# Second attention with four row groups for its scores, V between the rotations, one set of norm statistics; zeroing, sums and weight rows moved

## Chip, cores and metric

The kernel runs on one core of one Trainium2 chip. The metric is the device time of one execution in microseconds (us), and lower is better. The core has five engines that run side by side and wait for each other by semaphores: PE (TensorE, matmul), DVE (VectorE), ACT (ScalarE), POOL (GpSimd) and SP (SyncE, which only issues DMAs here).

## The reference, cut to what matters

The program is a small vision tower: 32 images, 17 tokens each (544 tokens), width 256, four blocks of attention and feed-forward, each with a layer norm ahead and a residual sum behind. The change touches the second block's mixture of eight experts, the whole third block, and the start of the fourth. In the reference's words, cut:

```python
h = h + _L1_ffn_ref(_layernorm(h), ...)          # 8 experts, all computed, top 2 weighted
h = h + _L2_attn_ref(_layernorm(h), ...)         # "second attention" below; norms its input again
h = h + _L2_ffn_ref(_layernorm(h), ...)          # 4 experts, hidden width 1408, top 2 weighted
h = h + _L3_attn_ref(_layernorm(h), ...)

def _L2_attn_ref(x, ...):
    residual = x
    mu, var = mean(x), mean((x - mu) ** 2)
    h = (x - mu) * rsqrt(var + 1e-5) * ln_scale + ln_bias
    c_q, c_kv = h @ w_down_q.T, h @ w_down_kv.T                  # 128 wide
    q, k, v = heads(c_q @ w_up_q.T), heads(c_kv @ w_up_k.T), heads(c_kv @ w_up_v.T)   # 16 heads of 64
    q, k = rotate(q), rotate(k)                                  # even and odd halves, cos and sin
    out = softmax(q @ k.T / 8) @ v
    return out @ w_out.T + residual
```

So the second attention's input is normed twice, once by the block and once inside. Each image attends only to its own 17 tokens.

## The kernel before, in words

Tokens lie in 5 tiles of 7 images (119 rows; the last has 4 images, 68 rows). The program of each engine is written out by hand in one order, and semaphores set who waits for whom; nothing is scheduled by a planner. Every matmul goes through `mm` (line 447), so all matmuls have that line; transposes on PE have their own. A matmul of float32 operands leaves two records in the profile, one of float32r operands one.

**First expert stage** (lines 693 to 733). 64 chunks `C` of hidden width, eight for each expert. PE runs `up1(C)`, then `down1(C-3)`. ACT applies bias and relu (1277, 1278) and rounds the weights of chunk `C+6` (1256); POOL subtracts to get the low part (1041); DVE splits the hidden values (1717). The gate weights are worked out on DVE at `C` 1 and 2 (`weights1`), and at `C` 4 and 5 PE transposes them behind `up1` (`weight_row`, 662) after a wait for `moe_rw`. At the end of each expert `collect` weighs the two halves of the sum in PSUM (1474) and adds them to the running sum (1478), half 0 first with both operations, then half 1. The next expert's first `down1` waits for the weighing of each half (`moe_acc`).

**Norms** (1422 to 1445). `norm_stats` gives mean and variance of each tile, POOL raises the variance to -1/2 (986), and `norm` writes the normed tiles (1444). Ahead of the second attention this runs twice, `n2` from `h` to `xn` and then `n2b` from `xn` to `yn`; PE transposes `yn`.

**Second attention** (736 to 823, 1286 to 1343, 1734 to 1800, 1045 to 1069). PE projects q and k in eight steps of four matmuls, each of which fills four of the eight PSUM banks; DVE multiplies them by cos and sin (1755), and POOL takes differences and sums (1051, 1053). V comes after the last step (765), with ACT copying it out (1295). Then comes a loop of 20 units, four heads of one tile each. A head's 64 components are spread so that one 128-row tile holds 32 components of each of four heads. For `scores2` ACT first writes a copy of q in which all rows but one head group's are zero (`mask2`, 1302), and PE multiplies all 128 rows: 8 matmuls for a unit into one bank. Of a unit then follow, each on its engine in program order: DVE adds the mask of images (1771) and takes the maximum (1774), POOL subtracts it (1061), ACT exponentiates (1315), DVE sums (1783) and inverts (1784), POOL scales (1068), PE transposes (`probs2`, 790), ACT copies (1322), PE mixes with V (`mix2`), ACT copies (1332), and after four units PE projects a tile's output (`project2`) and DVE adds it to `h` (1788). ACT's order in a turn is `exp2(u)`, `pt2_copy(u-3)`, `ot2_copy(u-4)`, `mask2(u+2)`; scores have three banks, transposes two, mixes two.

**Last expert stage** (826 to 870). 44 chunks; POOL makes low parts (1078) and, ahead of chunk 6, zeroes a region for the third attention in one memset (1076). SP's queue loads weight pieces, and between them the weight rows (`spread_weights`, 357).

Of the kernel before, what the change touches and what calls it, by code (L numbers as in the profile page):

```python
# [23 lines left out]
EARLY = 3  # L24
ROWS = GROUP * SEQ
# [39 lines left out]
def constants():  # L65
# [38 lines left out]
    parts["quad"] = (p[:, None] // 32) == np.arange(4)[None, :]  # L104
# [11 lines left out]
def build(nc, dram, out, stop=99):  # L116
    CONST, const_np = constants()
    ctx = ExitStack()
    with ctx:
# [17 lines left out]
        var = sb("var", [TILES])  # L137
        rstd = sb("rstd", [TILES])
# [106 lines left out]
        scaled = xn_flat[:, 0:TOK].rearrange("p (d t) -> p d t", d=KD)  # L245
# [15 lines left out]
        (qm2,), end = carve(flat_in, 0, [(2 * 8, ROWS)])  # L261
        assert end <= KD * 8 * 128
# [9 lines left out]
        zero3, _ = carve(BC, A3, [(2 * KD * BATCH * SLOT + QUADS * 192 + 2 * H3 * SLOT,)])  # L272
        (kx3, sm3, p3, pt3, ac3, sq3, aT3), end = carve(
# [33 lines left out]
        NORMS = ["n0", "n0f", "n1", "n1f", "n2", "n2b", "n2f", "n3", "n3f"]  # L307
        FED = [x for x in NORMS if x != "n2"]

        def nth(L, i=0):  # L310

            return TILES * NORMS.index(L) + i + 1

# [36 lines left out]
        def _(sp):  # L350
# [62 lines left out]
            if stop >= 6:  # L413
                for g in range(C2 // LOADED):
# [14 lines left out]
                    if g == RING2 // LOADED - 1:  # L429
                        spread_weights(E2, 2, rwb2)  # L430
# [14 lines left out]
        def _(pe):  # L445
# [247 lines left out]
            if stop >= 4:  # L693
# [8 lines left out]
                def up1(C):  # L702
# [33 lines left out]
            if stop >= 5:  # L736
# [1330 lines left out]
```

## Time and profile before

| | us |
|---|---|
| median of 3 runs (lowest, highest) | 930.22 (930.02, 930.63) |
| the profiled execution | 932.87 |
| its span | 931.0 |
| PE busy in it | 773.6 (83%) |
| DVE busy | 495.1 (53%) |
| ACT busy | 371.6 (40%) |
| POOL busy | 341.9 (37%) |

The first expert stage takes from about 263 to 470 us of the span, the two norms to 482, the second attention to 614 and the last expert stage from 618 to 838. The span leaves out some 2 us at the start and end of an execution. Busy shares mean little here, since each stage has its own limit; the views by stretch and the timeline are what to read. The profile gives the granted clock of PE as a share of 2.4 GHz: 1.00 is 2.4, and 0.50 is 1.2 GHz.

### The profile page before, as it was taken

Reading aid. Unit: us, or ns where it says so; the run is one execution under the profiler, and the core shown is the slowest. Engines: PE = TensorE matmul, PEld = TensorE weight load, DVE = VectorE, ACT = ScalarE, POOL = GpSimd, SP = SyncE. Lnnn points to the kernel's source line nnn. Section 1 sums busy time; section 2 is a strip of 40 time slices with the busy share of each in tenths; the row PEclk is TensorE's granted clock in tenths of the full one; section 3 lists DMA queues with packets and bytes.
Section 4 is the critical chain, followed back from the end, with each engine's and each line's share of the span. In section 5 each row is a group of like instructions: output and inputs, shape, how many; then the busy total and the mean of one; then the engine's idle time right before and its main releaser. Section 6 shows DMA issues by size and latency. Waiting matters only on the chain.

```text
span 931.0 us, 14966 instructions
## 1 busy us (share of the span) xinstructions
PE 773.6 (83%) x5997; PEld 673.1 (72%) x5997; DVE 495.1 (53%) x950; ACT 371.6 (40%) x724; POOL 341.9 (37%) x299
## 2 busy tenths in 40 slices
PE   4875586977889999999957789877999999998547
PEld 3543265654689999999945478657999999996434
DVE  0254458976463333343366464447465665644774
ACT  0121229723235655555410455533444444422220
POOL 0520010896154444444115554445343344401440
PEclk9885788998979999999979999978999999998757
DMA  9400040000004242221050000000423113000000
GB/s 374 161 0 1 1 180 1 0 1 1 0 1 181 75 193 92 91 92 46 1 203 0 1 2 1 1 1 1 168 72 134 68 69 108 30 1 1 3 3 24
DMA packets 11701, 55.43 MB, mean 60 GB/s; under 512 B 2451, under 2 KB 3429, under 8 KB 7537
## 3 DMA queue, kind: packets, MB, share of 16 engines
q1 hardware_dynamic: 11632, 54.49, 15.6%
q8 instruction: 47, 0.77, 0.3%
q14 instruction: 22, 0.17, 0.1%
HBM read 53.90 MB, written 0.58 MB: 59 GB/s over the span
## 4 chain that ended last, share of the span: by engine, by line
PE 62%; DVE 18%; POOL 8%; ACT 5%; issue 3%; DMA 2%; SPq 1%; ACTq 0%; DVEq 0%; POOLq 0%
PE PS L447 59%; POOL bc L1031 4%; POOL bc L1030 2%; DVE bc L1755 2%; DMA ring<-ws_dram 1%; PE PS L457 1%; DMA bc<-w_tok_dram 1%; DVE xn L1474 1%; POOL bc L1061 1%; DVE st L1428 1%; DVE xn L1444 1%; DVE xT L1478 1%; PE PS L632 1%; POOL rstd L986 1%; DVE bc L1771 1%
## 5 line engine op out<-in xcount | busy, mean ns | idle before, releaser
L447 PE MATMUL PS<-bc_r 128*128 128x272 f32 x1568 | 313.8, 292 | 11.4 <-DVE w_in L1840 6.2
L447 PEld LDWEIGHTS PS<-bc_r 128*128 128x128 f32 x1568 | 255.4, 192 | 14.3 <-POOL ring_r L1078 5.8
L447 PE MATMUL PS<-bc_r,ring_r 128*128 128x272 f32 x784 | 227.4, 292 | 0.0
L447 PE MATMUL PS<-bc 32*32 32x68 f32 (+11 forms) x1686 | 139.1, 322 | 49.8 <-DVE bc L1933 14.6
L447 PEld LDWEIGHTS PS<-bc 17*32 17x32 f32 (+8 forms) x1686 | 95.8, 147 | 84.6 <-DVE bc L1933 16.3
L447 PEld LDWEIGHTS PS<-bc_r,ring_r 128*128 128x128 f32 x784 | 150.5, 192 | 0.0
L1041 POOL TENSOR_TENSOR ring_r<-ring,bc_r 128x512 fp32r<-128x512 f32 x64 | 85.7, 1343 | 109.4 <-ACT bc_r L1256 108.4
L1078 POOL TENSOR_TENSOR ring_r<-ring,bc_r 128x768 fp32r<-128x768 f32 x44 | 83.4, 1899 | 109.6 <-ACT bc_r L1351 108.4
L1717 DVE TENSOR_TENSOR bc_r<-w_in,bc_r 128x544 fp32r<-128x544 f32 x64 | 51.2, 801 | 123.4 <-ACT bc_r L1278 123.2
L447 PE MATMUL PS<-ring_r,bc_r 128*128 128x272 f32 x512 | 100.8, 292 | 0.8 <-issue 0.6
L986 POOL TENSOR_TENSOR rstd<-var,cst 119x3 f32<-119x3 f32 (+1 forms) x18 | 15.0, 850 | 216.2 <-DVE var L1435 216.2
L1840 DVE TENSOR_TENSOR w_in<-w_in,PS 128x272 f32<-128x272 f32 x88 | 38.5, 437 | 84.5 <-ACT w_in L1375 84.4
L447 PEld LDWEIGHTS PS<-ring_r,bc_r 128*128 128x128 f32 x512 | 82.3, 192 | 1.2 <-issue 1.0
L1277 ACT ACTIVATE w_in<-PS,w_b 128x544 f32<-128x544 f32 x64 | 45.8, 715 | 87.9 <-PE PS L447 87.8
L447 PE MATMUL PS<-bc,misc 128*128 128x272 f32 x256 | 69.1, 419 | 11.9 <-POOL bc L1031 9.7
L447 PE MATMUL PS<-ring_r 128*128 128x272 f32 x256 | 74.8, 292 | 0.0
L1847 DVE TENSOR_TENSOR bc_r<-w_in,bc_r 128x272 fp32r<-128x272 f32 x88 | 74.1, 842 | 0.1
L1375 ACT ACTIVATE w_in<-PS 128x272 f32<-128x272 f32 x88 | 34.9, 397 | 95.7 <-PE PS L447 94.1
L447 PEld LDWEIGHTS PS<-bc,misc 128*128 128x128 f32 x256 | 48.9, 199 | 31.7 <-DVE bc L1677 11.2
L1677 DVE TENSOR_TENSOR_SCAN bc<-PS,bc 128x544 f32<-128x544 f32 x50 | 59.9, 1265 | 0.5 <-ACT PS L1223 0.5
L1256 ACT ACTIVATE bc_r<-ring 128x512 fp32r<-128x512 f32 x64 | 39.8, 629 | 25.3 <-PE PS L632 25.3
L447 PEld LDWEIGHTS PS<-ring_r 128*128 128x128 f32 x256 | 49.1, 192 | 0.0
(258 smaller groups left out, 1042.4 us busy)
## 6 DMA issues: line engine op xcount, KB each, us to landing
ring<-ws_dram SPq DMA_DIRECT2D x11, 1536.0 KB, 6.6
ring<-ws_dram SPq DMA_DIRECT2D x16, 1024.0 KB, 4.8
bc<-w_cat_dram SPq DMA_DIRECT2D x1, 3080.0 KB, 16.8
bc<-weight_row SPq DMA_DIRECT2D x8, 272.0 KB, 5.4
bc<-w_o_dram SPq DMA_DIRECT2D x2, 1024.0 KB, 14.0
ring<-w_all_dram SPq DMA_DIRECT2D x8, 256.0 KB, 5.1
bc<-patches_dram SPq DMA_DIRECT2D x1, 1632.0 KB
w_in<-w_in_dram SPq DMA_DIRECT2D x1, 1024.0 KB, 6.0
```

Of the source, the lines that this page charges most:

```text
L447: return nc.tensor.matmul(dst, lhsT, rhs, start=start, stop=stop)
L986: nc.gpsimd.tensor_tensor(rstd[:ROWS, a:b], var[:ROWS, a:b], bc(const("mhalf")[:ROWS, :], [ROWS, b - a]), ALU.pow).then_inc(sem("norm_rstd ...
L1031: ins = nc.gpsimd.tensor_tensor(now(t), now(t), b_t(t), ALU.add)
L1041: nc.gpsimd.tensor_tensor(lo1[:, q % RING1, :], raw1[:, q % RING1, :], as_f32(hi1[:, q % RING1, :]), ALU.subtract).then_inc(sem("w_lo"), 1)
L1078: nc.gpsimd.tensor_tensor(lo2[:, q % RING2, :], raw2[:, q % RING2, :], as_f32(hi2[:, q % RING2, :]), ALU.subtract).then_inc(sem("w_lo"), 1)
L1256: A(hi1[:, q % RING1, :], raw1[:, q % RING1, :], ACT.Copy).then_inc(sem("w_hi"), 1)
L1277: A(halves(act_f1[:, C % 3, :]), both(b), ACT.Relu, bias=w_b1[:, e, c:c + 1])
L1375: A(sil[:, u % 3, :], PS[:, 2 * (u % 2), 0:HALF], ACT.Silu).then_inc(sem("f2_s"), 1)
L1677: V.tensor_tensor_scan(hs_ring[:, k % RINGS, :], across(2 * (k % 2)), bx[:, c, :], 0.0, ALU.mult, ALU.add).then_inc(sem("m_hs"), 1)
L1717: V.tensor_tensor(h1[:, 2 * (C % SLOTS1) + LO, :], act_f1[:, C % 3, :], as_f32(h1[:, 2 * (C % SLOTS1) + HI, :]), ALU.subtract).then_inc(se ...
L1840: V.tensor_tensor(act_f2[:, u % 3, :], sil[:, u % 3, :], PS[:, 2 * (u % 2) + 1, 0:HALF], ALU.mult).then_inc(sem("f2_g"), 1)
L1847: V.tensor_tensor(half(h2[:, 2 * (C % SLOTS2) + LO, :], s), act_f2[:, u % 3, :], as_f32(half(h2[:, 2 * (C % SLOTS2) + HI, :], s)), ALU.sub ...
```

## The change

It leaves the arithmetic of the result as it was, but for the second norm, which is derived from the first one's variance `v`: both norms use the same mean, and the second's scale is the power -1/2 of `v(1 + 1e-5) + 1e-10`.

- Scores: `mask2` is gone. `scores2` multiplies 32 rows of q and k for each head, in four row groups of the array, one bank for each, so all four banks 0 to 3 belong to one unit at a time. Mixes have one bank (6) where they had two.
- ACT's order in a turn is now `ot2_copy(u-4)`, `pt2_copy(u-3)`, `exp2(u)`.
- Rotations go in 16 half steps over three pairs of banks, and V's ten matmuls follow steps 4 to 13, in banks 6 and 7.
- `yn` comes straight from `h`, ahead of `xn`; statistics, the wait for POOL and a second pass fall away; POOL's power and DVE's added operation work on twice as many columns.
- `collect` in the first expert stage weighs both halves before it adds either.
- The first stage's weight rows are transposed at `C` 6 and 7; the last stage's rows are sent by SP after its next piece and after the third attention's weights.
- The zeroing is four memsets, behind chunks 20, 24, 28 and 32.

```diff
-                    if g == RING2 // LOADED - 1:
+                    if g == RING2 // LOADED:
                         spread_weights(E2, 2, rwb2)
...
-                    if C == 4:
+                    if C == 6:
                         pe.wait_ge(sem("moe_rw"), 1)
                         last = weight_row(E1, range(4), (0, 0, 1, 1))
-                    if C == 5:
+                    if C == 7:
                         last = weight_row(E1, [4], [2])
...
+                def values2(n):
+                    i, g = n // 2, n % 2
+                    if n >= 2:
+                        pe.wait_ge(sem("a2_v_sb"), n - 1)
+                    mm(PS[:N[i], 6 + g, :], cT[:, 1, T0[i]:T0[i] + N[i]], w_uv[:, 512 * g:512 * g + 512])\
+                        .then_inc(sem("a2_v"), 1)
+                for n in range(16):
+                    u, s = n // 2, n % 2
                     j, pp = u // 4, u % 4
-                    if u >= 2:
-                        pe.wait_ge(sem("a2_r"), u - 1)
+                    if n >= 3:
+                        pe.wait_ge(sem("a2_r"), n - 2)
                     for eo in range(2):
-                        for s in range(2):
-                            last = mm(PS[:, b + 2 * eo + s, 0:HALF], (w_uq, w_uk)[j][:, 2 * pp + eo, :],
-                                      half(cT[:, j, :], s))
+                        last = mm(PS[:, 2 * (n % 3) + eo, 0:HALF], (w_uq, w_uk)[j][:, 2 * pp + eo, :], half(cT[:, j, :], s))
                     last.then_inc(sem("a2_eo"), 1)
+                    if 4 <= n < 4 + 2 * TILES:
+                        values2(n - 4)
...
-                    if u >= 3:
-                        pe.wait_ge(sem("u_sm"), u - 2)
-                    pe.wait_ge(sem("a2_qm"), u + 1)
-                    for m in range(4):
-                        for eo in range(2):
-                            last = mm(PS[:N[i], (0, 1, 6)[u % 3], ROWS * m:ROWS * m + N[i]],
-                                      qm2[:, 8 * (u % 2) + 2 * m + eo, 0:N[i]], k2[:, 2 * m + eo, r], eo == 0, eo == 1)
+                    if u >= 1:
+                        pe.wait_ge(sem("u_sm"), u)
+                    for eo in range(2):
+                        for b in range(4):
+                            w = slice(32 * b, 32 * b + 32)
+                            last = mm(PS[:N[i], b, 0:N[i]], q2[w, 2 * g + eo, r], k2[w, 2 * g + eo, r], eo == 0, eo == 1)
                     last.then_inc(sem("u_s"), 1)
...
-                    if u >= 2:
-                        pe.wait_ge(sem("a2_ot"), u - 1)
+                    if u >= 1:
+                        pe.wait_ge(sem("a2_ot"), u)
...
-                    if q == 6 and stop >= 7:
-                        nc.gpsimd.memset(zero3[0], 0.0).then_inc(sem("a3_zero"), 1)
                     pool.wait_ge(sem("w_hi"), C1 + q + 1)
                     nc.gpsimd.tensor_tensor(lo2[:, q % RING2, :], raw2[:, q % RING2, :], as_f32(hi2[:, q % RING2, :]),
                                             ALU.subtract).then_inc(sem("w_lo"), 1)
+                    if q in ZEROED and stop >= 7:
+                        z = ZEROED.index(q)
+                        nc.gpsimd.memset(zero3[0][:, ZERO * z:ZERO * (z + 1)], 0.0).then_inc(sem("a3_zero"), 1)
...
-                act.wait_ge(sem("a2_qk_sb"), 16)
-                mask2(0)
-                mask2(1)
...
                 for u in range(units + 4):
+                    if 4 <= u:
+                        ot2_copy(u - 4)
+                    if 3 <= u <= units + 2:
+                        pt2_copy(u - 3)
                     if u < units:
                         exp2(u)
-                    if 3 <= u <= units + 2:
-                        pt2_copy(u - 3)
-                    if 4 <= u:
-                        ot2_copy(u - 4)
-                    if u + 2 < units:
-                        mask2(u + 2)
...
+                        ins = V.tensor_scalar(var[:ROWS, 0, a:b], mv[:ROWS, a:b, 1], LN_EPS, None, ALU.add)
+                        if L == "n2":
+                            ins = V.tensor_scalar(var[:ROWS, 1, a:b], mv[:ROWS, a:b, 1], 1.0 + LN_EPS, LN_EPS * LN_EPS,
+                                                  ALU.mult, ALU.add)
+                        ins.then_inc(sem("norm_var"), 1)
...
+                for w, to in ((1, yn), (0, dst)) if L == "n2" else ((0, dst),):
+                    for i in range(TILES):
+                        if i in (0, EARLY):
+                            dve.wait_ge(sem("norm_rstd"), 2 * MEASURED.index(L) + (1 if i == 0 else 2))
+                        V.tensor_scalar(to[:N[i], i, :], src[:N[i], i, :], mv[:N[i], i, 0:1], rstd[:N[i], w, i:i + 1],
+                                        ALU.subtract, ALU.mult).then_inc(sem("norm_xn"), 1)
...
+                weigh(0)
+                if stage == 1 and not last:
+                    weigh(1)
+                if e:
+                    gather(0)
+                if stage == 2 or last:
+                    weigh(1)
+                if e:
+                    gather(1)
```

How the order moves at three places (names as in the code; `PS` is PSUM, `bc`, `w_in`, `xn` and `misc` are regions of SBUF; in brackets the semaphores an instruction waits for).

PE at the end of the rotations and the start of the unit loop, before. `128x272` are steps of q and k, `119x512` and `68x512` are V, and `119x119` from `w_in` are the first scores:

```order
L447 MATMUL PS<-bc 128x272 [waits a2_r]
L447 MATMUL PS<-bc 128x272 x3
L447 MATMUL PS<-bc 119x512 [waits a2_r] x8
L447 MATMUL PS<-bc 68x512 [waits a2_v_sb] x2
L447 MATMUL PS<-bc,w_in 119x119 [waits a2_qm,a2_qk_sb,a2_v_sb]
L447 MATMUL PS<-bc,w_in 119x119 x7
L447 MATMUL PS<-bc,w_in 119x119 [waits a2_qm]
```

The same place in the change, from V's last matmul on; `119x119` are the scores:

```order
L452 MATMUL PS<-bc 68x512 [waits a2_v_sb]
L452 MATMUL PS<-bc 128x272 [waits a2_r]
L452 MATMUL PS<-bc 128x272
L452 MATMUL PS<-bc 128x272 [waits a2_r]
L452 MATMUL PS<-bc 128x272
L452 MATMUL PS<-bc 119x119 [waits a2_qk_sb,a2_r,a2_v_sb]
L452 MATMUL PS<-bc 119x119 x7
```

V's matmuls stood in one block behind the last step; now each stands behind a step of its own, and two more steps follow the last of them. The scores wait for the rotated q and k themselves, where they waited for a masked copy of q (`a2_qm`) as well.

ACT at the start of the unit loop, from the exponential of the fourth unit on, before (1315 exponential, 1322 and 1332 copies out of PSUM, 1302 masked copy of q):

```order
L1315 ACTIVATE bc<-bc 119x476 [waits u_e]
L1322 ACTIVATE bc<-PS 119x476 [waits u_t]
L1302 ACTIVATE w_in<-bc,cst 128x952 [waits u_s]
L1315 ACTIVATE bc<-bc 119x476 [waits u_t,u_e]
L1322 ACTIVATE bc<-PS 119x476 [waits u_t]
L1332 ACTIVATE bc<-PS 128x238 [waits a2_o]
L1302 ACTIVATE w_in<-bc,cst 128x952 [waits u_s]
```

The same place in the change (1308 exponential, 1315 and 1325 the same two copies), from the first three exponentials on:

```order
L1308 ACTIVATE bc<-bc 119x476 [waits u_e] x3
L1315 ACTIVATE bc<-PS 119x476 [waits u_t]
L1308 ACTIVATE bc<-bc 119x476 [waits u_e]
L1325 ACTIVATE bc<-PS 128x238 [waits a2_o]
L1315 ACTIVATE bc<-PS 119x476 [waits u_t]
L1308 ACTIVATE bc<-bc 119x476 [waits u_t,u_e]
```

The masked copy is gone, and in a turn the exponential stands behind the copies of older units, where it stood ahead of them.

DVE at the end of an expert in the first expert stage, before (1717 splits hidden values of the next chunks, 1474 weighs a half, 1478 adds it):

```order
L1717 TENSOR_TENSOR bc_r<-w_in,bc_r 128x544 [waits f1_f,dve_chain]
L1717 TENSOR_TENSOR bc_r<-w_in,bc_r 128x544 [waits f1_f] x7
L1474 TENSOR_TENSOR xn<-PS,bc 128x544 [waits moe_y]
L1478 TENSOR_TENSOR xT<-xT,xn 128x2x272 [waits moe_acc]
L1474 TENSOR_TENSOR xn<-PS,bc 128x544 [waits moe_y,dve_chain]
```

The same place in the change (1726 splits, 1470 weighs, 1477 adds):

```order
L1726 TENSOR_TENSOR bc_r<-w_in,bc_r 128x544 [waits f1_f,dve_chain]
L1726 TENSOR_TENSOR bc_r<-w_in,bc_r 128x544 [waits f1_f] x7
L1470 TENSOR_TENSOR xn<-PS,bc 128x544 [waits moe_y] x2
L1477 TENSOR_TENSOR xT<-xT,xn 128x2x272 [waits moe_acc]
L1477 TENSOR_TENSOR xT<-xT,xn 128x2x272 [waits moe_acc,dve_chain]
```

The second weighing stood behind the first addition and now stands ahead of it.

## Rows read from the trace of the kernel before

**Rows 1.** View by stretch (us, busy us (records) of each engine, granted PE clock, DMA).

```profile
527.00:540.00 13.00, 9.20 (x68) 8.86 (x68) 6.86 (x13) 5.12 (x7) 4.94 (x6) 0.87 0.00 0
...
540.00:557.00 17.00, 14.66 (x139) 12.89 (x140) 9.45 (x20) 11.75 (x20) 9.48 (x10) 1.00 0.01 1
```

**Rows 2.** Timeline, 540 to 548 us (start, duration, engine, line; in brackets idle time before).

```profile
540.63 1.90 PE L447 MATMUL PS<-bc,w_in 128*119 128x119 f32 x16 [1.97 <-ACT w_in L1302]
...
542.46 0.63 PE L447 MATMUL PS<-bc 119*64 119x119 f32 x8
...
542.56 0.65 DVE L1771 TENSOR_TENSOR bc<-PS,cst 119x476 f32<-119x476 f32 x1 [1.99 <-PE PS L447]
...
543.02 0.67 PE L790 MATMUL PS<-cst,bc 119*119 119x119 f32 x4
...
543.25 0.65 DVE L1774 TENSOR_REDUCE misc<-bc 119x4 f32<-119x476 f32 x1
...
543.82 0.64 DVE L1783 TENSOR_REDUCE misc<-bc 119x4 f32<-119x476 f32 x1
...
543.98 0.98 POOL L1061 TENSOR_TENSOR bc<-bc,misc 119x476 f32<-119x476 f32 x1 [2.18 <-DVE misc L1774]
...
544.49 0.18 DVE L1784 RECIPROCAL misc<-misc 119x4 f32<-119x4 f32 x1
...
545.00 0.60 ACT L1315 ACTIVATE bc<-bc 119x476 f32<-119x476 f32 x1 [2.06 <-POOL bc L1061]
...
546.20 1.10 ACT L1302 ACTIVATE w_in<-bc,cst 128x952 f32<-128x952 f32 x1
...
547.44 1.90 PE L447 MATMUL PS<-bc,w_in 128*119 128x119 f32 x16
```

**Rows 3.** Second attention's output projection: timeline, and the line that adds it (ns min/median/max).

```profile
557.15 3.62 PE L447 MATMUL PS<-bc 128*119 128x256 f32 x16
...
L1788 DVE TENSOR_TENSOR h<-PS,h x5: 421/425/426, 560.8 to 613.9; 119x256 f32<-119x256 f32 x4, 68x256 f32<-68x256 f32 x1
```

**Rows 4.** Timeline and view by stretch, K=32 matmuls of the third attention.

```profile
906.82 1.29 PE L447 MATMUL PS<-bc,cst 32*128 32x136 f32 x16 [1.93 <-DVE bc L1949]
...
906.80:908.20 1.40, 1.29 (x16) 0.97 (x16) 0.41 (x1) 0.00 (x0) 0.00 (x0) 0.50 0.00 0
```

**Rows 5.** Timeline, 494 to 528 us: rotations and V.

```profile
496.40 22.75 DVE L1755 TENSOR_TENSOR bc<-PS,cst 128x272 f32<-128x272 f32 x64 [11.10 <-PE PS L447]
...
499.33 2.10 PE L447 MATMUL PS<-bc 128*128 128x272 f32 x8 [1.20 <-DVE bc L1755]
...
516.43 8.84 PE L447 MATMUL PS<-bc 128*119 128x512 f32 x20 [0.82 <-DVE bc L1755]
...
520.54 1.34 POOL L1053 TENSOR_TENSOR bc<-bc 128x544 f32<-128x544 f32 x1
...
527.02 3.56 PE L447 MATMUL PS<-bc,w_in 128*119 128x119 f32 x32 [1.75 <-ACT w_in L1302]
```

**Rows 6.** Timeline, 477 to 484 us: the two norms ahead of the second attention.

```profile
477.40 1.70 DVE L1444 TENSOR_SCALAR xn<-h,mv,rstd 119x256 f32<-119x256 f32 x5 [0.22 <-POOL rstd L986]
...
481.93 1.70 DVE L1444 TENSOR_SCALAR bc<-xn,mv,rstd 119x256 f32<-119x256 f32 x5 [0.23 <-POOL rstd L986]
```

**Rows 7.** View by stretch, fourth and fifth chunk of the first expert stage.

```profile
274.00:281.00 7.00, 4.73 (x27) 4.46 (x26) 4.05 (x8) 3.32 (x7) 2.86 (x3) 0.76 0.00 0
```

**Rows 8.** Waits of PE, 282 to 475 us (total us, times, longest us).

```profile
PE PS L447 <- DVE xn L1474: 4.3, 6, 0.8
```

**Rows 9.** Timeline, view by stretch and page, around the zeroing in the last expert stage.

```profile
634.87 5.65 POOL L1076 MEMSET bc<- 128x6656 f32 x1
...
636.20 4.35 DVE L1458 TENSOR_SCALAR misc<-misc 119x20 f32<-119x20 f32 x1
...
637.00:647.00 10.00, 4.38 (x22) 4.19 (x21) 8.02 (x13) 1.18 (x4) 5.29 (x2) 0.77 0.00 0
...
L1078 POOL TENSOR_TENSOR ring_r<-ring,bc_r 128x768 fp32r<-128x768 f32 x44 | 83.4, 1899 | 109.6 <-ACT bc_r L1351 108.4
```

More of the change, by code:

```diff
@@ L24 @@
 EARLY = 3
+LN_EPS = 1e-5
 ROWS = GROUP * SEQ
@@ L304, in as_f32, with nth_bn @@
             return ap.bitcast(F32)
-        NORMS = ["n0", "n0f", "n1", "n1f", "n2", "n2b", "n2f", "n3", "n3f"]
+        NORMS = ["n0", "n0f", "n1", "n1f", "n2b", "n2", "n2f", "n3", "n3f"]
         FED = [x for x in NORMS if x != "n2"]
+        MEASURED = [x for x in NORMS if x != "n2b"]
         def nth(L, i=0):
             return TILES * NORMS.index(L) + i + 1
+        def nth_bn(L, i=0):
+            return TILES * MEASURED.index(L) + i + 1
         def nth_T(L, i=0):
@@ L1042, in _ @@
                                             ALU.subtract).then_inc(sem("w_lo"), 1)
-                for L in ("n2", "n2b"):
-                    rstd_of(L)
+                rstd_of("n2")
             if stop >= 5:
@@ L1464, in collect, with weigh @@
                 first = E1 if stage == 2 else 0
-                for s in range(2):
-                    k = 2 * (first + e) + s + 1
-                    dve.wait_ge(sem("moe_y"), k)
+                def weigh(s):
+                    dve.wait_ge(sem("moe_y"), 2 * (first + e) + s + 1)
                     if e == 0 and s == 0:
@@ L1471, in collect, with gather @@
                         dve.wait_ge(sem("ld_rw"), 16 * (E1 - 1 if stage == 1 else E1 + E2 - 2))
-                    y = xT[:, :, HALF * s:HALF * (s + 1)]
-                    dst = scaled if e else y
+                    dst = scaled[:, s if stage == 1 else 0] if e else xT[:, :, HALF * s:HALF * (s + 1)]
                     V.tensor_tensor(dst, both(ACC + 2 * s), bc(half(row, s).unsqueeze(1), [128, KD, HALF]), ALU.mult)\
                         .then_inc(sem("moe_acc"), 1)
-                    if e:
-                        dve.wait_ge(sem("moe_acc"), k)
-                        ins = V.tensor_tensor(y, y, scaled, ALU.add)
-                        if last:
-                            ins.then_inc(sem("moe_ev"), 1)
-                            dve.wait_ge(sem("moe_ev"), 2 * stage - 1 + s)
-                        else:
-                            link(ins)
+                def gather(s):
+                    dve.wait_ge(sem("moe_acc"), 2 * (first + e) + s + 1)
+                    y = xT[:, :, HALF * s:HALF * (s + 1)]
+                    ins = V.tensor_tensor(y, y, scaled[:, s if stage == 1 else 0], ALU.add)
+                    if last:
+                        ins.then_inc(sem("moe_ev"), 1)
+                        dve.wait_ge(sem("moe_ev"), 2 * stage - 1 + s)
+                    else:
+                        link(ins)
+                weigh(0)
[7 more added lines that the diff above has]
+                    gather(1)
             def split_x(L, parts, ready):
@@ L1738, in _ @@
                 for i in range(TILES):
-                    norm_stats("n2b", i, xn)
-                norm("n2b", xn, yn)
-                for i in range(TILES):
                     ins = V.tensor_tensor(h[:N[i], i, :], h[:N[i], i, :], xn[:N[i], i, :], ALU.add)
```

88 lines of the change are left out of this document (32 added, 56 removed).

## The prediction

> **What bounds the kernel now.** The page gives PE 83% busy over the whole span, a mean over stages with different limits, so I read the stretches and then the timeline at each place that the diff touches.
>
> The largest place is the unit loop of the second attention. The view by stretch shows no full engine: of 17.00 us PE is busy 14.66 at a granted clock of 1.00, DVE 12.89, POOL 11.75, ACT 9.45 [rows 1]. So a ring of waits sets the pace, and the timeline shows which: scores (1.90), mask addition (0.65), maximum (0.65), POOL's subtraction (0.98), exponential (0.60), and then the masked copy of q, which starts only at 546.20, behind ACT's other copies, and takes 1.10; the scores at 547.44 wait for it, as those at 540.63 did ("1.97 <-ACT w_in") [rows 2]. From 540.63 to 547.44 two units pass: 3.40 each. The first scores start at 527.02 [rows 5] and the last output is added at 613.9, in 0.42 [rows 3]: 87.3 us.
>
> Ahead of it DVE multiplies without a pause, 64 × 0.355 = 22.75 us from 496.40 on; PE waits for DVE, makes V only behind it (8.84), and POOL's last pair and the masked copy follow until 527.02 [rows 5]. The norms before that run one after the other, 477.40 and 481.93 [rows 6]. In the expert stages I looked for waits of PE alone: 2.27 idle of 7.00 us at the fourth and fifth chunk [rows 7], 4.3 us on DVE's weighing of sums [rows 8], and 5.62 idle of 10.00 behind the zeroing, during which a small DVE operation lasts 4.35 [rows 9].
>
> **The change, part by part.** The terms are of the profiled execution, 932.87 us, which lies 2.65 above the median of 930.22.
>
> *Unit loop.* The masked copy goes, and the ring with it. What is left for a unit: DVE 0.65 + 0.65 + 0.64 + 0.18 = 2.12, with small gaps 2.15; POOL 2 × 0.98; ACT, without the copy of 1.10, about 1.2 of the same exponential and copies; PE 0.63 for the mix and 0.67 for the transposes [rows 2], and the scores. No row of before has scores of this form. The nearest are the third attention's: 16 records of 32 rows in 1.29 us at a clock of 0.50 [rows 4]. At 1.00 that is half, and for 119 columns where it has 136, 0.57; I take 0.6. The other end is today's 1.90, should the four row groups not run beside each other. So PE needs 1.9, and DVE binds at 2.15, except in a turn with a projection, 3.62 more on PE [rows 3]: 5.5, while DVE has nothing, because the next scores stand behind the projection. One unit's addition must free the four banks before the next scores; the scores' 0.6 fits under DVE's other three operations. To the last score there are 19 steps: 3 with a projection (16.5), 14 of DVE's (30.1), 2 of the last, shorter tile (3.4): 50.0. The rest is drain: two projections (7.2) and four short rounds of normalisation, transposes, mix and copy at about 1.7, together 14. That is 64.0. Before, the loop began at 0.87 of the clock [rows 1], and the new one begins with thinner PE work, so I add 3: 67.0, and the saving is 20.3. Bounds: 23.3 without the slow beginning; at three quarters of the clock throughout, five projection turns a third longer (9.2) make 73.2, saving 14.1.
>
> *Rotations and V.* Ten half steps carry V: PE needs half of 2.10, about 1.0 once it runs steadily, and a tenth of 8.84, 0.88 [rows 5]: 1.85, more than DVE's 4 × 0.355 = 1.42, so PE binds there. Six go at DVE's 1.42. That is 27.0, less PE's lead of three steps' banks, some 1.5: 25.5. With the start about 1 earlier (steps need half as many matmuls before DVE can begin) and POOL's last pair, 2 × 1.34, the scores start at 495.4 + 25.5 + 2.7 = 523.6 instead of 527.02: 3.4. Bounds 0 (PE is held by ACT's copies of V, two banks for ten matmuls) and 4.5.
>
> *Second norm.* PE's transposes wait for `yn`, which comes with the first norm's scale at 477.40 instead of 481.93 [rows 6]: 4.53, less some 0.2 for the added small operation. `xn` and the addition to `h` move behind it on DVE, 1.70 for the former; they lie in the 11.10 that DVE waits ahead of its first multiplication [rows 5]. 4.3; bounds 4.0 and 6, should PE be idle less and keep its clock.
>
> *Weight rows of the first stage.* PE waits for DVE's gate work at chunk 4; two chunks later that is done. The idle 2.27 goes, and of 4.73 busy at 0.76, work that takes 3.6 at full clock, at most 1.1 more [rows 7]: 3.4, bounds 2.3 and 4. If the rows then reach DVE too late (ACT's copy, SP's spreading them, and the next weight load behind those in SP's queue all come two chunks later), nothing is left, or 2 us are lost. The last stage's rows on SP: I take 0, since no wait for them is among the rows.
>
> *Sums out first.* PE waits for DVE between the two weighings, 4.3 us in all [rows 8]; the second no longer stands behind an addition. 3.8; bounds 3 and 4.3. The additions lie where DVE waits for split chunks; without that cover they would cost what they cost now, half of that 4.3.
>
> *Zeroing.* Today POOL's 5.65 holds DVE's operation for 4.35, and PE then idles 5.62 at a clock of 0.77 [rows 9]. Moved behind chunks 20 to 32, in four pieces of 1.41, it falls where POOL waits 109.6 us over 44 subtractions [rows 9], 2.5 between two. At the old place a subtraction (1.90) can still hold the small operation for about 1.2. So 5.62 − 1.2 = 4.4, and 1.0 of clock (4.38 at 0.77 is 3.4 at 1.00): 5.4. Bounds 3.5 and 6.5. Where the pieces go, a two-operand DVE instruction may be held as the small one is today, at most 4 × 1.41 = 5.65 on DVE; I count 0 since DVE is busy 4.19 of 10 in such a stretch, and 2 as a bound. The Trainium skill (SBUF — State Buffer, section "SBUF: two separate sides") calls the shared port an exclusive lock, which an operation with two SBUF inputs needs only against a GpSimd operation that reads SBUF; a memset reads nothing, so by it the pieces hold no such operation. The held operation of today is of one operand, so the trace agrees as far as it goes; by the rule the sum stays, and by the bound it is 2 less.
>
> Sum: 20.3 + 3.4 + 4.3 + 3.4 + 3.8 + 5.4 = 40.6. 932.87 − 40.6 = 892.3, and on the scale of the median **889.6**.
>
> **The rivals.**
> *PE falls to 1.2 GHz in the unit loop.* For it: the only 32-row matmuls in the trace stand at 0.50 [rows 4]. Against it: they come behind a wait of 1.93, and PE here would be busy about as large a share as the 14.66 of 17.00 that ran at 1.00 [rows 1]. A full unit's PE work becomes 1.13 + 1.26 + 1.34 = 3.73, above DVE's 2.15; 16 of them, four short (2.1) and five projections (7.24) are 104, 17 longer than now instead of 20.3 shorter: 889.6 + 37.3 = 927. Half of the loop so: 908.
> *The row groups run one after the other*, so that scores stay at 1.8: PE needs 3.1 for a unit, 16 × 3.1 + 4 × 1.8 + 5 × 3.62 + 3 = 78: saving 9.3 instead of 20.3, 900.6. Against it: today's 16 records of 119 columns take 1.90 at 1.00 [rows 2]; 136 columns at half the clock would by that take 1.90 × 2 × 136/119 = 4.3 in turn, and the row has 1.29 [rows 4]. The Trainium skill (TensorEngine Tiling (Array Packing), section "Key Properties") says that a change of tiling mode drains the array; the loop changes it twice in a unit. No row shows that cost; by that page the loop would lie between the forecast and this rival, and its chance is in that of this rival.
> *The small moves make new waits*: weight rows, sums and zeroing (3.4 + 3.8 + 5.4) give nothing: 902.
> *Slower than before*: PE at 1.2 GHz in the loop and in the rotations as well, where PE's 27 us of matmuls would bind at about 46, some 19 more: 946. It decides from about seven tenths of both stages at that clock, since 37 + 19 must outweigh 40.6.
>
> **How the numbers follow.** Forecast 0.66, clock of the loop 0.17, row groups in turn 0.07, small moves 0.07, slower 0.03. The terms' upper bounds add 3.0 + 1.1 + 1.7 + 0.6 + 0.5 + 1.1 = 8 to the saving, 881.6, and I go to 879 for clock that the rotations may win as well. At the slow end the two other cases (901, 902) with 3 to 4 of the terms' low ends make 905; beyond it lie the two clock cases, 0.20. The forecast alone: 881 to 898. A difference under 0.2%, 1.9 us, can't be told from none in this kernel. Faster 0.95, within 0.2% 0.01, slower 0.04 (the last rival and a cold loop without the small gains).
>
> **What would show it.** Right: scores of about 0.6 at a clock near 1.00, DVE as what PE and POOL wait for at 2.1 to 2.2 per unit; first scores near 512 (527.02 less 3.4, 4.3, 3.4 and 3.8); no idle PE behind chunk 4 and chunk 6; the small gate operation near 0.2 to 1.5. Wrong: a granted clock of 0.5 to 0.7 in the loop; score groups of 1.8; PE waiting for DVE's addition between scores for more than DVE's own work; PE waiting for `ld_rw` at a first sum; DVE operations of over 1 us at chunks 20 to 32.

## The result, and the profile after

The changed kernel takes **891.82 us** (median of 4 runs, 891.32 to 893.65) against 930.42 (4 runs, 930.02 to 931.6): a ratio of 0.9587, interval 0.957 to 0.9603. The forecast was 889.6, in a range of 879 to 905. The profiled execution takes 893.65, its span 891.5; like that of the kernel before, it lies about 2 us above its median, and the lengths below are of these two executions.

To see where the 39.5 us of span come from, both timelines are cut at the same instructions: the first matmul of the first expert stage and its last small ones (on `w_b`), PE's first transpose of `yn`, the first rotation, the first scores, the last addition to `h`, and the end. In the first row are the cuts' own starts, below it lengths between them.

| stretch | before | after | saved | forecast |
|---|---|---|---|---|
| start of the first expert stage | 262.90 | 263.14 | −0.2 | 0 |
| first expert stage (weight rows, sums) | 206.89 | 197.16 | 9.7 | 3.4 + 3.8 |
| to the first transpose of `yn` (norms) | 12.60 | 9.51 | 3.1 | 4.3 |
| to the first rotation; to the first scores | 14.01; 30.62 | 13.32; 27.61 | 3.7 | 3.4 |
| unit loop | 87.33 | 70.63 | 16.7 | 20.3 |
| from there to the end (zeroing) | 316.65 | 310.13 | 6.5 | 5.4 |

**Unit loop.** The changed kernel by stretch, with the columns of [rows 1]:

```profile
500.00:506.00 6.00, 5.91 (x22) 3.53 (x20) 5.12 (x15) 1.78 (x3) 4.17 (x4) 1.00 0.00 0
506.00:510.70 4.70, 0.00 (x0) 0.00 (x0) 1.90 (x6) 0.00 (x0) 4.07 (x4) 1.00 0.00 0
510.00:523.00 13.00, 9.91 (x113) 7.74 (x114) 9.23 (x18) 4.24 (x8) 8.72 (x10) 0.53 0.01 2
523.00:540.00 17.00, 17.00 (x120) 13.16 (x120) 8.20 (x17) 5.93 (x13) 8.21 (x9) 0.55 0.00 1
540.00:557.00 17.00, 16.37 (x227) 12.63 (x228) 13.92 (x29) 8.51 (x20) 11.39 (x12) 1.00 0.01 1
```

PE does nothing for 4.70 us, and from the first scores to about 538 the granted clock is 0.50, also in the 17.00 us in which PE is never idle (their 0.55 holds the last 2 us); from 540 on it is 1.00. The timeline of the same loop, one cold turn, the first projection, and then turns at the full clock:

```profile
510.74 1.12 PE L452 MATMUL PS<-bc 32*119 32x119 f32 x16 [4.83 <-POOL bc L1056]
512.61 1.17 PE L452 MATMUL PS<-bc 32*119 32x119 f32 x16 [0.75 <-DVE bc L1775]
...
525.07 2.16 PE L452 MATMUL PS<-bc 32*119 32x119 f32 x24
...
526.30 0.65 DVE L1775 TENSOR_TENSOR bc<-PS,cst 119x476 f32<-119x476 f32 x1 [1.07 <-PE PS L452]
...
527.16 1.16 PE L792 MATMUL PS<-cst,bc 119*119 119x119 f32 x4
...
528.25 2.16 PE L452 MATMUL PS<-bc 32*119 32x119 f32 x24
...
534.46 6.62 PE L452 MATMUL PS<-bc 128*119 128x256 f32 x40
...
543.51 0.69 PE L452 MATMUL PS<-bc 32*119 32x119 f32 x16
544.39 0.63 PE L452 MATMUL PS<-bc 119*64 119x119 f32 x8 [0.19 <-ACT bc L1315]
544.95 0.68 PE L792 MATMUL PS<-cst,bc 119*119 119x119 f32 x4
545.56 0.69 PE L452 MATMUL PS<-bc 32*119 32x119 f32 x16
```

A cold turn (525.07 to 528.25) takes 3.18 us without a gap on PE, and DVE waits 1.07 for PE in it; a turn at 1.00 (543.51 to 545.56) takes 2.05. Scores take 0.69 and 1.17, where [rows 2] had 1.90. The ring through ACT is gone: PE's longest wait here is 0.19. At the full clock DVE's units start at 542.62, 544.62 and 546.63 without a wait between them, so DVE binds there, as forecast, with PE nearly full beside it.

**Rotations and norms.** Timeline of the changed kernel:

```profile
469.35 1.87 DVE L1440 TENSOR_SCALAR bc<-h,mv,rstd 119x256 f32<-119x256 f32 x5 [0.62 <-POOL rstd L989]
471.13 1.70 DVE L1440 TENSOR_SCALAR xn<-h,mv,rstd 119x256 f32<-119x256 f32 x5
...
499.70 1.48 DVE L1759 TENSOR_TENSOR bc<-PS,cst 128x272 f32<-128x272 f32 x4 [0.29 <-PE PS L452]
501.48 1.48 DVE L1759 TENSOR_TENSOR bc<-PS,cst 128x272 f32<-128x272 f32 x4 [0.29 <-PE PS L452]
```

Half steps with V come every 1.78 us and DVE waits 0.29 for PE in each, as the forecast's 1.85 against 1.42 has it. `yn` is first, `xn` behind it.

**Expert stages.** By stretch, the place of [rows 7] and a steady part of the first stage, and the timeline at the place of [rows 9] and at one piece of the zeroing:

```profile
274.00:281.00 7.00, 7.00 (x58) 6.97 (x57) 4.18 (x9) 3.95 (x7) 4.11 (x4) 1.00 0.00 0
...
320.00:360.00 40.00, 40.00 (x319) 39.87 (x318) 14.72 (x22) 23.94 (x39) 18.32 (x14) 1.00 0.47 178
```

```profile
603.28 1.84 POOL L1079 TENSOR_TENSOR ring_r<-ring,bc_r 128x768 fp32r<-128x768 f32 x1 [1.16 <-ACT bc_r L1342]
603.39 1.76 DVE L1454 TENSOR_SCALAR misc<-misc 119x20 f32<-119x20 f32 x1
...
606.20 0.49 PE L452 MATMUL PS<-bc_r 128*128 128x272 f32 x2 [1.48 <-DVE w_in L1844]
...
669.40 1.85 POOL L1079 TENSOR_TENSOR ring_r<-ring,bc_r 128x768 fp32r<-128x768 f32 x1 [2.65 <-ACT bc_r L1342]
...
670.16 1.39 DVE L1851 TENSOR_TENSOR bc_r<-w_in,bc_r 128x272 fp32r<-128x272 f32 x1
...
707.66 1.49 POOL L1083 MEMSET bc<- 128x1664 f32 x1
...
707.93 0.42 DVE L1844 TENSOR_TENSOR w_in<-w_in,PS 128x272 f32<-128x272 f32 x1
708.28 0.43 DVE L1851 TENSOR_TENSOR bc_r<-w_in,bc_r 128x272 fp32r<-128x272 f32 x1
```

PE has no idle time left in either stretch of the first stage, neither the wait of [rows 7] nor those of [rows 8]. In the last stage the small DVE operation is still held, for 1.76 instead of 4.35, now by POOL's subtraction, and PE idles 1.48 instead of 5.62. Two DVE operations of two inputs run at 0.42 and 0.43 while a piece of the zeroing runs, so it doesn't hold them. The operation of 1.39 at such a chunk looks like the prediction's sign of being wrong, but it stands beside POOL's subtraction; the kernel before has such operations too, of up to 1.72 (L1847). PE is busy 64.98 of 65.00 us from 665 to 730, where the four pieces lie.

### The profile page after: what moved, and what is told of

It reads as the page before. It is cut to its first block, busy times and chain, and to the rows that moved or that the text cites. A ratio compares the mean times of both kernels' runs of the same rounds, so it can differ in the third digit from the quotient of the medians.

```text
span 891.5 us, 14921 instructions
## 1 busy us (share of the span) xinstructions
PE 758.9 (85%) x5997; PEld 659.1 (74%) x5997; DVE 481.2 (54%) x940; ACT 355.2 (40%) x704; POOL 342.8 (38%) x300
## 4 chain that ended last, share of the span: by engine, by line
PE 70%; DVE 14%; POOL 8%; ACT 4%; issue 3%; DMA 1%; SPq 0%; DVEq 0%; POOLq 0%; ACTq 0%
PE PS L452 66%; POOL bc L1035 4%; POOL bc L1034 3%; DMA bc<-w_tok_dram 1%; PE PS L792 1%; PE PS L462 1%; PE PS L637 1%; DVE bc L1628 1%; DVE st L1419 1%; POOL rstd L989 1%; DVE xn L1440 1%; DVE bc L1686 1%; DVE bc L1759 1%; DVE h L1506 1%; DVE bc L1919 1%
## 5 line engine op out<-in xcount | busy, mean ns | idle before, releaser
L452 PE MATMUL PS<-bc_r 128*128 128x272 f32 x1568 | 308.5, 290 | 2.6 <-DVE w_in L1844 1.5
L452 PEld LDWEIGHTS PS<-bc_r 128*128 128x128 f32 x1568 | 251.9, 189 | 3.8 <-issue 1.7
L452 PE MATMUL PS<-bc 32*32 32x68 f32 (+12 forms) x2006 | 159.5, 331 | 46.9 <-DVE bc L1937 14.7
L452 PEld LDWEIGHTS PS<-bc 32*32 32x32 f32 (+9 forms) x2006 | 112.6, 163 | 86.6 <-issue 19.7
L1045 POOL TENSOR_TENSOR ring_r<-ring,bc_r 128x512 fp32r<-128x512 f32 x64 | 87.5, 1371 | 98.3 <-ACT bc_r L1260 97.3
L1726 DVE TENSOR_TENSOR bc_r<-w_in,bc_r 128x544 fp32r<-128x544 f32 x64 | 46.5, 728 | 122.5 <-ACT bc_r L1282 122.3
L989 POOL TENSOR_TENSOR rstd<-var,cst 119x3 f32<-119x3 f32 (+3 forms) x16 | 14.2, 900 | 216.7 <-DVE var L1426 188.1
L1851 DVE TENSOR_TENSOR bc_r<-w_in,bc_r 128x272 fp32r<-128x272 f32 x88 | 74.5, 846 | 0.1
L452 PEld LDWEIGHTS PS<-bc,misc 128*128 128x128 f32 x256 | 51.4, 206 | 29.1 <-POOL bc L1035 10.5
```

The lines of the kernel that those rows point to most:

```text
L452: return nc.tensor.matmul(dst, lhsT, rhs, start=start, stop=stop)
L1045: nc.gpsimd.tensor_tensor(lo1[:, q % RING1, :], raw1[:, q % RING1, :], as_f32(hi1[:, q % RING1, :]), ALU.subtract).then_inc(sem("w_lo"), 1)
L1726: V.tensor_tensor(h1[:, 2 * (C % SLOTS1) + LO, :], act_f1[:, C % 3, :], as_f32(h1[:, 2 * (C % SLOTS1) + HI, :]), ALU.subtract).then_inc(se ...
L1851: V.tensor_tensor(half(h2[:, 2 * (C % SLOTS2) + LO, :], s), act_f2[:, u % 3, :], as_f32(half(h2[:, 2 * (C % SLOTS2) + HI, :], s)), ALU.sub ...
```

## The experiments

All stand on the changed kernel, with one edit each where nothing else is said. Ratios are against the kernel before, run on the same chip; the change's is 0.9587 (0.957 to 0.9603). The kernel before had medians of 932.00 (first four experiments), 932.65 (next four that undo a part) and 931.79 (one_group, v_behind and the last two) beside them, where it had 930.42 beside the change, so a difference of 1 or 2 us between two times shows nothing by itself; small effects are read from the stretches.

### What holds the clock down in the loop

The theory was that the wait of 4.83 and thinly filled first turns let the clock fall, and that PE, then the bound, stays at 1.2 GHz until a projection; the rival, that matmuls of 32 rows are granted the low clock. Three kernels add matmuls that nothing uses.

**fill_gap**

```diff
                 pe.wait_ge(sem("a2_v_sb"), 2 * TILES)
+                for z in range(9):
+                    mm(PS[:, 7, 0:HALF], w_uq[:, z % 8, :], half(cT[:, 0, :], z % 2))
                 pe.wait_ge(sem("a2_r"), 16)
```

> Nine matmuls that nothing uses (w_uq times cT into the free bank 7) stand in the 4.83 us in which PE waits ahead of the first scores; the first turns stay as they are. Theory (the wait and the thin first turns let the clock fall, and it stays low until a projection fills PE): the first scores run at 1.00 in about 0.6, but PE is busy only about a third of the next three turns, so the clock falls in them and part of the loss comes back: about 887, between 883 and 891.8. Rival (matmuls of 32 rows themselves are granted the low clock): the first scores run in 1.17 at 0.50 as they do now, 891 to 893.

**fill_units**

```diff
                     if u < units:
                         scores2(u)
+                    if u < 4:
+                        for z in range((2, 2, 2, 1)[u]):
+                            mm(PS[:, 7, 0:HALF], w_uq[:, z % 8, :], half(cT[:, 0, :], z % 2))
```

> Two matmuls that nothing uses behind the scores of units 0, 1 and 2 and one behind those of unit 3; the wait ahead of the first scores stays. Theory (wait and thin turns): the first scores are still at 0.50, but PE is full in the first turns and the clock comes back before the first projection, so that full turns go from 3.17 to 2.0: about 885 to 890. Rival (matmuls of 32 rows are granted the low clock): 0.50 until the first projection as now, and the added matmuls cost up to 3 us: 892 to 895.

**fill_both** has both edits.

> Both fillings. Theory (wait and thin turns): the granted clock is 0.9 to 1.00 from the first scores on, turns of 2.0 to 2.2 from the start where the change has 3.17, the loop 61 to 64 us long instead of 70.6: 882 to 886. Rival (matmuls of 32 rows are granted the low clock): 0.5 to 0.6 up to the first projection, 891 to 895.

Measured: 890.01 (ratio 0.9553, 0.9531 to 0.9575), 886.92 (0.9525, 0.9501 to 0.9549) and 885.32 (0.9493, 0.9466 to 0.9519). Loops, cut as above: 70.10, 63.82 and 62.88. By stretch, first fill_gap:

```profile
505.00:510.70 5.70, 3.44 (x51) 2.52 (x53) 2.56 (x4) 0.33 (x1) 3.03 (x3) 0.95 0.00 0
510.70:514.00 3.30, 2.13 (x30) 1.64 (x27) 2.94 (x8) 0.87 (x2) 2.79 (x3) 0.50 0.00 0
...
524.00:530.00 6.00, 6.00 (x57) 4.59 (x55) 3.71 (x9) 2.85 (x6) 3.48 (x4) 0.50 0.01 3
```

then fill_units:

```profile
510.70:514.00 3.30, 3.30 (x22) 2.15 (x21) 1.38 (x3) 0.60 (x1) 0.98 (x1) 0.50 0.00 0
514.00:518.00 4.00, 4.00 (x43) 2.54 (x42) 3.27 (x8) 0.60 (x1) 2.84 (x3) 0.89 0.00 0
518.00:524.00 6.00, 5.09 (x80) 3.70 (x81) 5.54 (x12) 3.68 (x8) 5.39 (x7) 1.00 0.02 4
```

and fill_both:

```profile
510.70:514.00 3.30, 3.30 (x41) 2.23 (x40) 2.82 (x5) 0.60 (x1) 1.46 (x2) 1.00 0.00 0
...
518.00:524.00 6.00, 5.22 (x84) 3.90 (x79) 5.54 (x13) 3.66 (x9) 5.40 (x7) 1.00 0.00 1
```

With the gap alone filled the first scores (507.19) take 0.69, but the clock is down by the third turn and the loop is as long as in the change within 0.6; with the turns filled it comes back while PE is full, and it stays at 1.00 although matmuls of 32 rows go on. So the rival falls as it was put. The theory was short of something too: in the change PE is busy 17.00 of 17.00 us from 523 on and the clock stays low until the projection, while in fill_units it is back at 514.9, 6.4 us after the first scores, with PE just as full but with 128-row matmuls of 272 columns among the others. In all ten profiles, the change's among them, in which the clock was low ahead of the first projection, it came back within 4 us of that projection's start, in the change at 538.2 behind 534.46. So turns that are full of the unit's own small matmuls kept the level that they found in these kernels, and the clock came back with the projection's or the added matmuls; one_group, below, shows full turns that did not keep it.

Either the wait or the thin turns lose the clock: in the change it is down at the first scores, right behind the wait, and with the wait filled it falls in the third turn. The gap alone is worth under a microsecond of the loop, and its expected 887 was too good by 3.

### The row groups

**groups_in_turn**

```diff
-                    for eo in range(2):
-                        for b in range(4):
+                    for b in range(4):
+                        for eo in range(2):
```

> The two matmuls of a head follow each other, so that neighbouring matmuls lie in one row group, and only the second of a pair can run beside the first of the next. Theory (groups run beside each other where neighbours differ): scores take 1.5 to 2 times as long (1.7 to 2.3 at 0.50, 0.9 to 1.3 at 1.00), the cold turns go from 3.17 to 3.7 to 4.3: 898 to 905. Rival (the order doesn't matter, each group keeps its own queue, or the 0.6 comes from the matmuls being small): scores stay at 1.17 and 0.69, 891 to 893.

893.3 (0.9585, 0.9563 to 0.9606): the same. First scores, its timeline:

```profile
511.11 1.17 PE L452 MATMUL PS<-bc 32*119 32x119 f32 x16 [4.83 <-POOL bc L1056]
```

Later turns take 1.19 and 0.71, where the change has 1.17 and 0.69. The order doesn't matter beyond that, as the rival said; whether the groups do was left open by that, so the next kernel takes them away.

**one_group**

```diff
-                            w = slice(32 * b, 32 * b + 32)
+                            w = slice(0, 32)
```

> All four score banks are multiplied from the rows 0 to 31, so that all scores of a unit are in one row group and those of the first head stand for all four heads; everything else as in the change. Theory (the 0.69 at 1.00 comes from four groups working beside each other): 16 records in turn, three to four times as long, 1.9 to 2.8 at 1.00 and 3.8 to 4.7 at 0.50; turns at 1.00 go from 2.0 to over 3, and the loop from 70.6 to 90 to 105: 912 to 926. Rival (matmuls of 32 rows are short by themselves, the group has nothing to do with it): 0.69 and 1.17 as before, 891 to 893.

934.66 (1.0016, 0.9998 to 1.0035), above what was expected. Its timeline, and below it four stretches:

```profile
516.46 3.55 PE L452 MATMUL PS<-bc 32*119 32x119 f32 x16 [0.75 <-DVE bc L1775]
```

```profile
512.00:540.00 28.00, 26.34 (x126) 23.71 (x128) 10.94 (x22) 5.81 (x11) 10.56 (x11) 0.50 0.00 1
540.00:560.00 20.00, 20.00 (x108) 16.89 (x108) 6.93 (x14) 4.27 (x9) 5.75 (x6) 0.62 0.00 1
...
555.20:562.00 6.80, 6.80 (x52) 5.78 (x51) 2.46 (x5) 0.94 (x2) 0.98 (x2) 1.00 0.00 1
562.00:575.50 13.50, 13.50 (x72) 11.55 (x71) 5.45 (x11) 3.82 (x8) 4.77 (x5) 0.50 0.00 1
```

The same 16 records take 3.55 at 0.50, three times 1.17, and 1.92 at 1.00, where the change has 0.69: the four groups work beside each other, whatever the order. And the loop takes 114.88, since PE is the bound and its clock is 0.50 most of the time: it comes back in the first projection (552.98 to 557.72) and falls again at 562, though PE is idle neither before that nor behind it. A low clock can outlast the idle time ahead of it, and here it came without any.

### The smaller parts, undone one at a time

**one_memset**

```diff
-        ZEROED = (20, 24, 28, 32)
+        ZEROED = (5,)
```

> The change with the zeroing back in one memset ahead of chunk 6. Theory (the whole of the gain between the end of the second attention and the end of the run, 6.6 us, is the zeroing's): 898.4, PE idle over 5 us behind chunk 6 with a clock of about 0.77 there, and the gate operation at 4 us or more. Rival (the gain there comes from the weight rows on SP, which also moved): 892 to 894.

898.54 (0.9632, 0.9609 to 0.9655), and 316.97 from the loop's end on, 6.8 more than the change: the theory, and nothing is left for the weight rows on SP. The waits are those of before, and the clock from 604.67 to 614.67, the place of [rows 9], is 0.83 (before 0.77, in the change 1.00):

```profile
602.54 5.65 POOL L1083 MEMSET bc<- 128x6656 f32 x1
603.87 4.35 DVE L1454 TENSOR_SCALAR misc<-misc 119x20 f32<-119x20 f32 x1
610.82 0.79 PE L452 MATMUL PS<-bc_r 128*128 128x272 f32 x2 [5.62 <-DVE w_in L1844]
```

**rows_early**

```diff
-                    if C == 6:
+                    if C == 4:
...
-                    if C == 7:
+                    if C == 5:
```

> The change with the first stage's weight rows transposed at chunks 4 and 5 again. Theory (PE's wait of 2.3 and the clock around it, 3.4 by the prediction): 894.6 to 895.8, with a wait of 2.3 at the row's transposes. Rival (the wait is given back by the weighing of the first sums, which then comes later or earlier): 892 to 893.

ACT's copies of the rows move back in the same way. 893.51 (0.9582, 0.9557 to 0.9607), between the two expectations and no measurable difference; the stage takes 198.67 instead of 197.16, 1.5 more. Its waits (total us, times, longest), and below them the stretch of [rows 7]:

```profile
PE PS L667 <- DVE misc L1721: 1.3, 1, 1.3
```

```profile
274.00:281.00 7.00, 5.65 (x47) 5.36 (x46) 3.91 (x8) 3.50 (x9) 2.96 (x3) 1.00 0.00 0
```

PE waits 1.3, not 2.3, and the clock doesn't fall behind it. The first 5 us of the stage ran at 0.50 here and at 0.59 in the profile of before, so PE came to the wait later.

**sums_as_before**

```diff
-                if stage == 1 and not last:
-                    weigh(1)
                 if e:
                     gather(0)
-                if stage == 2 or last:
-                    weigh(1)
+                weigh(1)
```

> The change with each half of a sum weighed and added before the other is weighed. Theory (six waits of PE for the second weighing): 895.6 to 896.1, and 4.3 us of waits on the weighing. Rival (the splitting of chunks, which then comes earlier, gives it back): 892 to 894.

898.36 (0.9635, 0.9612 to 0.9657); the stage takes 202.85, 5.7 more than the change, and the waits of [rows 8] are back:

```profile
PE PS L452 <- DVE xn L1470: 4.3, 6, 0.8
```

That is the theory, but dearer: the interval lies above the change's, and the stage costs 1.4 more than these waits. PE idles 4.6 us in it, 0.3 of that for ACT, where the change has none, and is busy 198.21 instead of 197.16 us with the same matmuls.

**two_norms** works the second norm out from the first one's output, with statistics, power and pass of its own, as before; cut to where DVE does it:

```diff
+                for i in range(TILES):
+                    norm_stats("n2b", i, xn)
+                norm("n2b", xn, yn)
```

> The change with the second norm worked out from the first one's output again. Theory: PE gets the normed tiles 4.3 later, 896.1, within 0.5. Rival (part of it is covered by PE's or DVE's other work): 893 to 895.

896.68 (0.9607, 0.9579 to 0.9635). From the stage's end to the first transpose of `yn` it takes 13.49 instead of 9.51: 4.0 of the 4.3. By its time alone it could not be told from the change, since the intervals overlap.

**v_behind**

```diff
-                    if 4 <= n < 4 + 2 * TILES:
-                        values2(n - 4)
+                for n in range(2 * TILES):
+                    values2(n)
```

> The change with V's ten matmuls in one block behind the last half step, still in two banks. Theory (V between the steps costs the rotations less than V by itself): the rotations run at DVE's 1.42 a half step, 22.8 instead of 24.9, then V takes 8.8 or more, less the 2.7 of POOL's last pair that it covers: first scores 4 later, and they come straight behind V without a wait of 4.83, so that the clock is still 1.00 for the first of them: 893.5 to 896. Rival (the clock held up by V right ahead of the loop gives back what the place costs): 888 to 892.

892.95 (0.9593, 0.9577 to 0.9609): the same as the change, between the two expectations. First rotation to first scores takes 29.39 instead of 27.61, but the loop 68.94 instead of 70.63. V right ahead of the scores leaves PE a wait of 0.68 instead of 4.83, and the first three scores run at full clock:

```profile
509.88 0.69 PE L452 MATMUL PS<-bc 32*119 32x119 f32 x16 [0.68 <-ACT bc L1299]
511.35 0.69 PE L452 MATMUL PS<-bc 32*119 32x119 f32 x16 [0.78 <-DVE bc L1775]
512.81 0.69 PE L452 MATMUL PS<-bc 32*119 32x119 f32 x16 [0.78 <-DVE bc L1775]
515.16 1.17 PE L452 MATMUL PS<-bc 32*119 32x119 f32 x16 [1.66 <-DVE bc L1775]
```

So V's place takes 1.8 off the rotations and 1.7 of it is given back in the loop.

### A version that beats both

The first unit reads the rotated q and one pair of k, and DVE's first addition writes over space of the pair before the last; neither needs POOL's last pair.

**first_early**

```diff
-                pe.wait_ge(sem("a2_qk_sb"), 16)
...
+                    if u < 4:
+                        pe.wait_ge(sem("a2_qk_sb"), 8 + 2 * (u + 1))
...
-                        dve.wait_ge(sem("a2_qk_sb"), 16)
+                        dve.wait_ge(sem("a2_qk_sb"), 14)
```

> A unit's first scores wait only for the rotated q and the one pair of k that they read, and DVE's first addition for the pair whose space it writes over, so that the first scores needn't wait for POOL's last pair. Theory: first scores 2.7 earlier, the first subtraction 2.5 earlier, the loop still at 0.50 up to its first projection: 889, between 888 and 890. Rival (POOL's last pair holds the first subtractions all the same): under 1 gained, 891 to 892.

888.13 (0.9531, 0.9513 to 0.955), as the theory had it. First rotation to first scores: 24.88, 2.73 less; loop 69.77.

**first_early_fill** is first_early with three unused matmuls ahead of the loop and those of fill_units.

> The early first scores, three matmuls that nothing uses ahead of them, and two, two, two and one behind the scores of units 0 to 3. Theory (the two gains add, since one takes away a wait and the other holds the clock): 2.5 below the kernel with both fillings, 881 to 884, at a clock over 0.9 throughout the loop. Rival (the earlier start only lengthens the thin first turns): 884.5 to 886.

**880.77** (0.9454, 0.9438 to 0.947), the fastest of all and 11 us below the change: 24.84 to the first scores, a loop of 63.06, and the clock is held:

```profile
510.00:520.00 10.00, 8.39 (x113) 6.14 (x110) 9.26 (x20) 4.71 (x11) 8.82 (x10) 1.00 0.01 2
520.00:540.00 20.00, 19.30 (x227) 14.93 (x225) 14.52 (x31) 9.71 (x22) 14.02 (x15) 1.00 0.01 2
```

The two gains add. The time is 4.6 below fill_both's, where 2.5 was expected, and just under the range of 881 to 884; by stretches the rotations are 2.8 shorter than fill_both's and the loop is as long within 0.2.

## Why the prediction was right, and where it was off

The time lay 2.2 us above the forecast. The mechanisms of its sum were there, but the loop lost the clock for nine of its twenty turns, which the sum had at 3 us. The sizes were off in both directions, and that the errors nearly cancelled was luck: by the table the loop gave 3.6 and the norms 1.2 less than forecast, the first expert stage 2.5, the zeroing 1.1 and the rotations 0.3 more.

- *Unit loop, 20.3 forecast, 16.7 measured.* The masked copy's ring went, scores came out at 0.69 where 0.6 was taken, and a turn at full clock takes 2.05 where it said 2.15. The term that was mis-sized is "I add 3" for the slow beginning. With the clock held the loop takes 62.88 (fill_both), close to the sum's 64.0 without that term; so the beginning costs 70.63 − 62.88 = 7.8. The rival with PE at 1.2 GHz in the loop happened for nine of twenty turns, at a lower price than it put on them: 3.73 for a cold unit, where 3.18 was measured. What speaks for or against it had been read wrongly. The busy share of the loop as a whole is high, but ahead of it PE waits 4.83 and its first three turns are thin, and there the clock is lost; after that PE is full, but the clock came back only with the first projection, at about 538. And the matmuls of [rows 4] are not the only ones of 32 rows in the trace of before: 128 records of another form (32 rows, 68 columns) ran at 1.00, which spoke against 32 rows as the reason for the low clock:

```profile
868.70:871.10 2.40, 1.51 (x128) 1.31 (x128) 1.41 (x2) 0.00 (x0) 0.00 (x0) 1.00 0.00 0
```

- *Row groups.* The rival of groups in turn is out: 0.69 in the change, and 3.55 against 1.17 at the same clock when there is only one group. The Trainium skill (TensorEngine Tiling (Array Packing), section "Key Properties") has a drain at each change of tiling mode. In the turn shown above PE goes from transposes of 119 rows to scores of 32 and back to 119 with one gap, 0.19, which the row puts down to ACT's copy; no cost of a drain is seen in these rows.
- *Rotations and V.* 3.7 for 3.4 in the stretch, 1.8 of it by moving V (v_behind). But the move brings the kernel nothing: v_behind is as fast as the change, since 1.7 is lost again in the loop. PE's wait for POOL's last pair, which V used to cover, came in its place. The forecast put POOL's 2.7 into the sum, and overlooked that it leaves PE idle ahead of a loop that begins thin.
- *Second norm.* 4.0 by two_norms, 4.3 forecast. The table's 3.1 differs from it by the clock. The stretch takes 8.6 in nine of the kernels with the new norm, where PE's transposes near its start take 2.44 as before, and 9.5 in three, the change's profile among them, where they take 4.11 at a clock of 0.58. Like with like it is 12.60 − 8.63 = 4.0. Before and after:

```profile
472.13 2.44 PE L675 MATMUL PS<-cst,xT 128*119 128x128 f32 x20
...
462.64 4.11 PE L680 MATMUL PS<-cst,xT 128*119 128x128 f32 x20
```

- *Weight rows and sums, 3.4 + 3.8 forecast, 9.7 measured.* The sums gave 5.7: the wait view's 4.3 is less than the waits cost. The rows gave the rest, 206.89 − 202.85 = 4.0: 2.1 of it is idle time of PE, and 2.0 goes with the clock, which was 0.50 from 277.2 to 280.6 and for which the sum had 1.1. Where the clock didn't fall (rows_early) they are worth 1.5. Neither part met a new wait; that rival is out.
- *Zeroing, 5.4 forecast, 6.5 in the table, 6.8 undone.* The idle time fell by 5.62 − 1.48 = 4.14, near the 4.4 of the sum; the rest, 2.4, is put down to the clock, of which the sum took 1.0. The stretch of [rows 9] was cut at 647, and its slow clock, 0.51 from 642.4 on, went on to 649.3. The pieces cost nothing where they went, 0.42 and 0.43 for DVE beside one. By the Trainium skill (SBUF — State Buffer, section "SBUF: two separate sides") an operation with two SBUF inputs is held only by a GpSimd operation that reads SBUF; of the two, L1851 has both its inputs there, and the trace agrees with its 0.43 beside a piece and its 1.39 beside POOL's subtraction, which reads SBUF.
- The rival on the slower side (both stages at 1.2 GHz) did not come: the rotations stayed at 1.00.

## What to carry to other kernels

When a ring of waits is taken out of a loop, look at what PE does in the first turns, not in the mean: an empty pipeline can lose the clock, and PE stayed slow here long after it was full. A few unused, full-sized matmuls in such turns, timed to lie in waits that are there anyway, were worth 6.5 us by themselves and 11 with an earlier start, more than most of the real edits. A wait on "all of it" ahead of a loop is worth splitting into what each of the first turns reads.

## What the runs showed that was not expected

- A full PE did not bring the clock back by itself: 17.00 of 17.00 us busy at 0.55 in the change. One row group for all heads made the loop 114.88 us, 27.6 longer than that of the kernel before with its full rows, and the granted clock averaged 0.57 to 0.66 in stretches in which PE was busy 20.00 of 20.00 us, 1.00 for some 7 us around a projection's end and 0.50 otherwise. Which property of the small matmuls (rows, columns, changes of form) does that was not separated.
- Six waits that sum to 4.3 in the view of waits cost 5.7 in the stage: 0.3 is a wait for ACT, and PE is busy 1.05 longer with the same 1542 records. An estimate for that: records last 0.29 and start 0.125 apart (319 in 40.00 us), so each interruption adds about 0.16 of busy time, 1.1 for seven.
- The start of the first expert stage runs at 0.50, 0.59 or 0.68 for its first 5 us in kernels that are the same up to there, and the wait for the weight rows was 2.3 long at 0.59 and 1.3 at 0.50, one profile each.
